# Mixture of experts: first and second choices scattered to two tables with plain writes, added by TensorE in the combine

### Which function is being tuned?

```python
top_p, top_i = jax.lax.top_k(probs, TOP_K)               # TOP_K = 2 of N_EXP = 8
top_p = top_p / jnp.sum(top_p, -1, keepdims=True)
...
cap = int(np.ceil(N * TOP_K / N_EXP * CAP_F))            # 2560 rows for each expert
keep = within < cap
slot = jnp.where(keep, sorted_exp * cap + within, N_EXP * cap)
padded_tokens = jnp.zeros((N_EXP * cap + 1, H), x.dtype).at[slot].set(x[tok_id])[:-1]
...
act = jax.nn.gelu(jnp.einsum('ech,ehf->ecf', exp_in, moe_w1), approximate=False)
exp_out = jnp.einsum('ecf,efh->ech', act, moe_w2).reshape(N_EXP * cap, H)
weighted = exp_out * padded_probs[:, None].astype(exp_out.dtype)
moe = jnp.zeros((N, H), exp_out.dtype).at[padded_ids].add(weighted)
return hidden_after_attn + moe.reshape(S, B, H)
```

### What was edited?

The table `sums` becomes two tables of 8192 rows, one behind the other. Where the chunk's expert is a row's second choice the row number is the token, where it is the first choice it is the token plus 8192. Every row has one writer, so the scatter is a plain write; the wait at the start of each expert and `escrap` go. The clear covers 16 pieces instead of 13. The experts' loop (first ten chunks unrolled, then a hardware loop of ten chunks a pass) is written out in full. The combine loads both tables, in pieces where each partition reads four neighbouring rows (2 KB), and sums the two by matmuls with the identity into one PSUM tile, written with a stride of four.

```diff
-EMPTY = 5 * 8 * P
+EMPTY = 2 * NT + 5 * 8 * P
...
-            n_sums = (NT + EMPTY) // (P * 8)
+            n_sums = 2 * NT // (P * 8)
...
-    period = 2 * per
-    for t in range(period):
-        yield Chunk(t, t, n, True, per, 0)
-    with eng.Fori(1, n // period) as i:
-        for k in range(period):
-            yield Chunk(i * period + k, k, n, False, per, i)
-    for t in range(n, n + lag):
-        yield Chunk(t, t % period, n, True, per, t // period)
+    for t in range(n + lag):
+        yield Chunk(t, t % (2 * per), n, True, per, t // (2 * per))
...
-                    nc.vector.tensor_copy(token[k][:], xr[k][:, :, D])
                     dve.wait_ge(is_first, c.times(1, 1))
+                    nc.vector.scalar_tensor_tensor(token[k][:], first[k][:], float(NT), xr[k][:, :, D], ALU.mult, ALU.add)
...
-                    if c.seat() == 0:
-
-                        for k in range(2):
-                            wait(pool, added[k], c.before(k) * 64)
-
-                    wait(pool, scrapped, c.times(1, 0))
-                    nc.gpsimd.tensor_tensor(scrap[:], E.ident[:, 0:1], E.ident[:, 0:1], ALU.mult).then_inc(scrapped, 1)
                     for j in range(4):
                         pool.indirect_dma_start(t["sums"], bass.IndirectOffsetOnAxis(ap=token[c.seat()][:, j:j + 1], axis=0),
-                                                yo[c.par][:, j, :], None, compute_op=ALU.add).then_inc(added[c.par], 16)
+                                                yo[c.par][:, j, :], None).then_inc(added[c.par], 16)
...
-        src = t["sums"][0:NT, :].rearrange("(n p) d -> p n d", p=P)
+        src = [t["sums"][k * NT:(k + 1) * NT, :].rearrange("(n p j) d -> p n (j d)", p=P, j=4) for k in range(2)]
+        held = (E.bufH, E.bufA)
...
-                n = 4 * PIECE
-                sp.dma_start(E.bufH[:, k * PIECE * CH:(k + 1) * PIECE * CH].rearrange("p (n d) -> p n d", d=D),
-                             src[:, k * n:(k + 1) * n, :]).then_inc(sums_in[k], 16)
+                for choice in range(2):
+                    sp.dma_start(held[choice][:, k * PIECE * CH:(k + 1) * PIECE * CH].rearrange("p (n x) -> p n x", x=4 * D),
+                                 src[choice][:, k * PIECE:(k + 1) * PIECE, :]).then_inc(sums_in[k], 16)
...
-                    pe.wait_ge(sums_in[c // PIECE], 16)
+                    pe.wait_ge(sums_in[c // PIECE], 32)
                 wait(pe, o_ready, c - 3)
+                o = pm[c % 4][:].rearrange("p (q j) -> p j q", j=4)
                 for j in range(4):
-                    i = nc.tensor.transpose(pm[c % 4][:, j * P:(j + 1) * P], E.bufH[:, c * CH + j * P:c * CH + (j + 1) * P],
-                                            E.ident)
+                    at = slice(c * CH + j * P, c * CH + (j + 1) * P)
+                    nc.tensor.matmul(o[:, j, :], E.bufH[:, at], E.ident, start=True, stop=False)
+                    i = nc.tensor.matmul(o[:, j, :], E.bufA[:, at], E.ident, start=False, stop=True)
                 i.then_inc(turned, 1)
```

More of the change, by code:

```diff
@@ L68, in constants @@
         "token": tile_token,
-        "empty": NT + (np.arange(5)[None, :, None] * 8 * P + p[:, None, None] * 8 + np.arange(8)[None, None, :]).reshape(P, 40),
+        "empty": 2 * NT + (np.arange(5)[None, :, None] * 8 * P + p[:, None, None] * 8 + np.arange(8)[None, None, :]).reshape(P, 40),
     }
@@ L1384, in experts @@
         hid = many(2, "ehid", [P, 4, CH])
-        scrap = sb(st, "escrap", [P, 1])
         pX = [ps(st, f"e_pX{i}", [P, CH]) for i in range(2)]
@@ L1391, in experts @@
         added = sems(st, "e_added0", "e_added1")
-        (turned, xT_ready, hidden, active, made, y_ready, is_first, parts_made, weight_ready,
-         scrapped) = sems(
+        (turned, xT_ready, hidden, active, made, y_ready, is_first, parts_made, weight_ready) = sems(
             st, "e_turned", "e_xT_ready", "e_hidden", "e_active", "e_made", "e_y_ready", "e_is_first", "e_parts_made",
-            "e_weight_ready", "e_scrapped")
+            "e_weight_ready")
         src = t["slots"][0:SLOTS, :].rearrange("(c j p) d -> p c j d", p=P, j=4)
```

### What does the profiler show before the change?

The page is one execution under the profiler, slowest core; times in us unless marked ns, Lnnn a source line. Parts: engine busy times, 40 slices in busy tenths (PEclk is TensorE's granted clock), DMA queues, the critical chain, the costliest instruction groups (busy, mean ns, idle before and its releaser), DMA issues. The chain is left out here.

```text
span 1658.3 us, 17027 instructions
## 1 busy us (share of the span) xinstructions
PE 1240.3 (75%) x5376; PEld 712.5 (43%) x5376; DVE 1137.8 (69%) x1821; ACT 916.6 (55%) x1477; POOL 839.9 (51%) x670
## 2 busy tenths in 40 slices
PE   5698989898989898856567766555410899999953
PEld 2233434343434343325344444354310677777642
DVE  5789898889898989959579888677520343343323
ACT  3896969596969695427767787543210333322310
POOL 6545445353536151035334444307776488788881
PEclk8899999999999999976579899755555899999985
DMA  6000000000000000038000000001111555555437
GB/s 236 1 0 0 1 0 0 1 0 0 1 0 0 0 0 1 0 136 291 0 1 2 0 0 0 1 1 53 54 53 50 108 81 85 90 78 79 58 34 209
DMA packets 80429, 70.69 MB, mean 43 GB/s; under 512 B 7760, under 2 KB 70640, under 8 KB 79984
## 3 DMA queue, kind: packets, MB, share of 16 engines
q1 hardware_dynamic: 50928, 46.61, 8.9%
q0 software_dynamic: 27136, 19.15, 8.5%
q10 hardware_dynamic: 2304, 4.20, 0.7%
HBM read 28.97 MB, written 40.96 MB: 42 GB/s over the span
## 5 line engine op out<-in xcount | busy, mean ns | idle before, releaser
L722 DVE TENSOR_TENSOR_SCAN g<-a,w 128x1024 f32<-128x1024 f32 x256 | 563.4, 2265 | 50.6 <-PE yp L344 43.1
L344 PE MATMUL yp<-g,diag_cb 128*128 128x512 f32 x1024 | 495.9, 631 | 65.4 <-DVE yg L673 37.1
L344 PEld LDWEIGHTS yp<-g,diag_cb 128*128 128x128 f32 x1024 | 198.2, 200 | 352.2 <-issue 243.3
L472 ACT ACTIVATE a<-dt,A 128x1024 f32<-128x1024 f32 x256 | 287.6, 1144 | 109.3 <-DVE g L722 106.3
L1500 POOL DMA_INDIRECT sums<-eyo,etoken x160 | 249.2, 1558 | 46.1 <-issue 42.4
L1447 ACT ACTIVATE ehid<-e_pH 128x512 f32<-128x512 f32 x160 | 95.6, 597 | 210.2 <-PE e_pH L1429 210.2
L1463 DVE TENSOR_SCALAR eyo<-e_pY,eweight 128x128 f32<-128x128 f32 x160 | 45.0, 344 | 186.1 <-DMA sums<-eyo,etoken 132.1
L1312 POOL DMA_INDIRECT slots<-orows,oidx x128 | 123.1, 962 | 90.8 <-DVE oidx L1273 52.1
L1436 PEld LDWEIGHTS e_pY<-w,ehid 128*128 128x128 f32 x1280 | 149.1, 192 | 19.2 <-issue 18.7
L1429 PE MATMUL e_pH<-exT,w 128*128 128x512 f32 x320 | 146.1, 599 | 5.8 <-DVE exT L1455 5.7
L1436 PE MATMUL e_pY<-w,ehid 128*128 128x128 f32 x1280 | 149.5, 275 | 0.4 <-DVE eyo L1463 0.4
(11 more groups left out here) (205 smaller groups left out, 1985.3 us busy)
## 6 DMA issues: line engine op xcount, KB each, us to landing
slots<-blank SPq DMA_DIRECT2D x20, 528.0 KB, 6.2
exr<-slots SPq DMA_DIRECT2D x40, 264.0 KB, 3.0
sums<-blank SPq DMA_DIRECT2D x13, 512.0 KB, 6.4
w<-in_w SPq DMA_DIRECT2D x16, 256.0 KB, 3.6
bufH<-sums SPq DMA_DIRECT2D x8, 512.0 KB, 7.2
out<-cfo ACTq DMA_DIRECT2D x16, 256.0 KB, 4.2
bufH<-in_x SPq DMA_DIRECT2D x1, 3072.0 KB, 15.8
bufX<-in_xT SPq DMA_DIRECT2D x1, 3072.0 KB, 22.7
```

What stands on the lines that cost most here:

```text
L344: i = nc.tensor.matmul(yp[:, q * CH:(q + 1) * CH], E.diag_cb[:, h, n, :], g_[j % G_RING][:, q * CH:(q + 1) * CH], start=(n == 0), stop=(n ...
L472: nc.scalar.activation(a[j_ring(g, j)][:], dt[g % 2][:, h, :], ACT.Exp, scale=E.A[:, h, n:n + 1]).then_inc(decay_ready, 1)
L722: nc.vector.tensor_tensor_scan(g_[j % G_RING][:], a[j_ring(g, j)][:], w[:, h, :], 0.0, ALU.mult, ALU.add).then_inc(scanned, 1)
```

### How long did it take before?

| what | us |
|---|---|
| median of 3 runs | 1659.24 (1658.37 to 1663.49) |
| profiled execution, its own time | 1660.09 |
| its span | 1658.3 |
| first matmul of the experts | 1292.63 |
| one chunk on TensorE (start of `e_pY` to the next, 1338.15 to 1345.59) | 7.44 |
| one chunk on GpSimd (first scatter to the next chunk's, 1593.34 to 1600.84) | 7.50 |
| VectorE idle before `eyo`, until a scatter landed | 132.1, 28 times |
| TensorE busy of 100 us, 1400 to 1500 / of 80 us, 1500 to 1580 | 98.19 / 76.03 |
| last transposes and matmuls of norm_mid | 816 |
| last issue of the 13 clears of `sums`, issue to landing 5.4 to 7.6 | 776.8 |
| first load of the combine, issue to landing | 4.07 |
| granted TensorE clock, 1300 to 1500 / 1629 to 1640 | 1.00 / 0.53 |

### Did it help?

New time over old: 0.991, so faster.

The kernel took 1645.61 us (median of 4 runs, 1643.04 to 1646.78) against 1659.53 us for the kernel before (median of 4 runs): ratio 0.991, 95% interval 0.9895 to 0.9926, so 13.9 us faster. The profiled execution took 1646.78 us, its span is 1645.0 us.

A forecast was written before the change was run, and what follows sets the result against it. With plain scatters a chunk takes GpSimd 5.0 us, so TensorE alone bounds the experts: combine starts 22 us earlier but takes 11 us more, about 40 us. Net 11 us faster: 1648 us, between 1637 and 1659.

The forecast's parts named there:

- 22 less and 11 more: Whole kernel: combine starts 22 us earlier after shorter experts, combine itself 11 us longer, net 11 us faster, 1648 us.
- nearly matched: Experts: a chunk costs GpSimd 7.50 us of scatters and TensorE 7.44 us of matmuls; waits at each expert put GpSimd behind.
- The end of TensorE's work: End of the experts: TensorE finishes at 1595 instead of 1599.7, giving back some of its idle time.
- some 6 us of idle time: Second half of the experts: idle time TensorE has to give back, some of it at loop passes.
- passes of the hardware loop: Experts' loop: some of TensorE's some 6 us of idle time was placed at these passes.
- The tail: After TensorE's end: 1.1 us weighting, 5.0 four scatters, 2.3 to land, 3 barrier; combine starts at about 1607.
- two bounds: Combine: TensorE's matmuls and the transfers each give about 40 us, 11 us more than before.
- The bound by TensorE: Combine: 128 full matmuls instead of 64 transposes, 30 us at full clock plus a few us at half clock.
- The bound by transfers: Combine: 12.6 MB at 396 GB/s is 32 us, plus 4 to 5 before the first matmul and 3 of last store.
- The clears: Before the experts: three more, some 6 us, end near 790, ahead of norm_mid's 816, and cost nothing.
- The way to lose: Combine stays at half clock, matmuls take 60 us, experts give only 18 back: 1671 us; chance of slower 0.10.

### Why was the prediction right, and where its steps missed?

The change made the experts 24.9 us shorter and the combine 11.2 us longer, net 13.3 us of span and 13.9 us in the medians. The prediction said 22 less and 11 more, 1648 us; 1645.6 us was measured. That the sum for the experts came so near is in part luck: TensorE's work ended 3.9 us earlier than forecast, and what follows it took 2.0 us longer.

**What ended the experts late.** The prediction held that GpSimd and TensorE were nearly matched (7.50 and 7.44 us a chunk), that waits for all scatters issued so far, at each expert's start, put GpSimd behind, and that a plain scatter at 0.96 us instead of 1.56 would free it. That was right, and the runs sharpen it: the backlog needs two things together. With the adding scatters alone put back into the new kernel, the stretch from the first scatter to the combine was 303.5 us; with the waits (and the small `escrap` operation of each chunk) alone 298.1 us; with both 326.0 us; with neither 297.9 us. The two single costs sum to 5.7 us, both together cost 28.1. An adding scatter every 1.86 us takes 7.43 us of a 7.44 us chunk, so a wait that costs about 2.2 us in the kernel before, seven times, is never made up; a plain one takes 1.26 us, 5.05 us a chunk, and the 2.4 us left over swallow the wait. This is the main cause of the measured outcome: dropping the add alone, with the old loop and the old waits kept, brought the whole gain (298.1 us against 322.8 before). The 24.9 us split up, by the starts of the scatters, into 15.7 us at the seven starts of experts (chunk steps of 9.5 to 10.3 us instead of 7.5), 2.2 us for 39 steps of 7.50 instead of 7.44, 2.8 us because GpSimd can now follow TensorE's shorter steps at the end (7.01 and 5.05 us), 1.8 us for the last chunk's own scatters, 1.0 us of landing, and 1.4 us of single longer steps. The step is 7.50 and not 7.43 us because `escrap` adds 0.07 us to a chunk; `escrap` and the waits were put back together only, so their shares are read from the lengths of the steps and not from a run of each.

**Why the waits were there.** The Trainium skill, page "DMA: Bandwidth & Descriptors", section "Rules for kernel authors", says that an accumulating DMA reads its destination and writes it later, and that another write in between is lost, so one waits for the earlier DMA's semaphore. No run here shows a lost addition. In this change every row of the two tables has one writer, so nothing is left to wait for; that is why the second table belongs to the plain write.

**The end of TensorE's work.** Forecast at 1595 from some 6 us of idle time given back; it was 1591.1, against 1599.7 before. The idle time came from VectorE, which was held up before it wrote `eyo`, the buffer that the scatters read, until earlier scatters had landed, and so was late with the next transposed rows, `exT`. TensorE's waits in the experts before (us in total, times, longest):

```profile
PE e_pH L1429 <- DVE exT L1455: 5.7, 6, 2.1
PE e_pY L1436 <- DVE eyo L1463: 0.4, 1, 0.4
```

This term was sized too small. From its first to its last chunk TensorE took 294.9 us before and 286.0 us after, 9.0 us less, of which the profile shows only these 6.1 us as idle. The prediction put some of the idle time down to passes of the hardware loop. That step was wrong: with the loop put back and scatters plain TensorE was busy 260.00 of 260 us, and the stretch stayed 298.1 us.

**The tail.** Forecast as 1.1 us of weighting, 5.0 of scatters, 2.3 to land and 3 for the barrier, 11.4 us behind TensorE, combine at about 1607. Measured 13.4 us, combine at 1604.5. Two terms were too small and one too large. The last two chunks' matmuls end 3.6 us apart while four scatters take 5.05 us, so the last chunk's scatters start 1.5 us late (1594.05); and from the last issue at 1597.84 plus 2.2 us to land there are still 4.5 us to the first load (the same before, from 1621.41 and 3.2 us), not 3. Scatters and landing together took 6.0 us and not 7.3, as the landing counts from the last scatter's start. The earlier end of TensorE outweighed what was left.

**The combine.** Forecast as about 40 us by both of two bounds; it took 40.5 against 29.3 us. The bound by TensorE was the one that held: it worked without a break for 31.8 us from 1609.75 on, 0.43 us a matmul for the first 6 us at half clock and 0.22 us after; with 5.2 us before its first matmul and 3.5 us after its last that is the 40.5 us. With one of the two matmuls left out the combine took 36.9 us, limited by the last load; so 7.6 of the 11.2 us would be due for the doubled bytes anyway, and the full matmuls add 3.6. The bound by transfers was sized at 32 us plus 4 to 5 ahead and 3 behind, 39 to 40 us, above the 36.9 us measured: data already move in the time ahead of the first matmul, so that time was counted twice in part. That both bounds gave the same number was therefore chance; the one by transfers lies some 3 us lower.

**The long rows.** They are what kept the transfers below TensorE: with 512-byte rows for both tables the combine took 45.7 us, 5.2 more. Without them the change would have gained 8.7 us instead of 13.9 (1650.4 us against 1659.1 for the kernel before, measured beside it).

**The clears.** Three more went in; the last was issued at 782.7 us (776.8 before), well ahead of the last matmuls of that phase at 816, as forecast, and the first scatter moved by 0.3 us only.

**The way to lose.** Half clock all through the combine was the feared case. The clock was at half (0.50 to 0.52) when the combine began, TensorE having stood idle since 1591.1, and it was full again 6 us after its work resumed. That cost about 28 records of 0.21 instead of 0.11 us, some 3 us. In other kernels with the same combine the stretch at half clock was down to 3.5 us, and the combine down to 39.2 us.

### What carries over to other kernels?

When two engines need nearly the same time for a step (here 7.43 and 7.44 us), an occasional wait on one of them is paid in full and adds up, though with a little slack it costs nothing. So price two costs together as well as apart before dropping the "larger" one. Letting each output row have one writer, and adding the copies in a matmul that is needed for the transpose anyway, trades serial scatters for bytes; read them in rows long enough (2 KB here, 390 GB/s while only loads ran, against 297 with 512 bytes), and expect the consumer to be the next bound.

### What did the runs show of the hardware?

- An indirect DMA of 128 rows of 512 bytes costs GpSimd 1.55 us with an add and 0.96 us without, with 0.30 us between two; it lands 3.2 and 2.2 us after its start.
- The written-out program with add and waits took 3.2 us longer than the same work with the hardware loop (326.0 against 322.8 us). Some of its chunks take GpSimd 7.8 us instead of 7.5, as one of their scatters holds it for about 1.86 us instead of 1.55. The cause stays open.
- Writing PSUM with a stride of four elements shows no cost: two records of a matmul take 0.22 us at full clock in the combine, and 32 take 3.73 us in the experts, 0.23 for two, where PSUM is written in order. With the stride taken out of the combine two records took 0.22 us as well.
